# Destinations first, row loads on another queue, and later weight stores in a fused two-layer kernel with a mixture of experts

## The chip, the cores and the metric

The kernel runs on one core of a Trainium2 chip. The metric is device time in microseconds of one launch, lower is better, taken as the median of several runs. PE is the matrix engine, ACT, DVE and POOL are the scalar, vector and GpSimd engines, and SP is the engine that only issues transfers. All five run their own instruction streams and meet only through semaphores.

## The reference

Eight sequences of 256 tokens, 256 wide, pass four residual blocks. The second one, around which most of the change lies, is cut here to its core; the others stand in words.

```python
x = x + L0_attn(layernorm(x))      # 16 heads, linear attention with decay
# L0_ffn: 64 experts, 8 per token, capacity C = 2*N*8/64 = 512 rows for each expert
logits = x @ gate_w.T;  probs = softmax(logits);  scores, idx = top_k(probs, 8)
pos = arange(P) - starts[e_sorted];  valid = pos < C
xbuf = zeros((E, C, D)).at[e_sorted, pos].set(x[tok_sorted], mode='drop')
y = einsum('ecf,edf->ecd', silu(xbuf @ w_gate) * (xbuf @ w_up), w_down)
out = zeros((N, D)).at[tok_sorted].add(y[e_sorted, safe_pos] * (s_sorted * valid))
x = x + out
x = x + L1_attn(layernorm(x))      # 16 heads of 128, decay, RMS norm, sigmoid gate, output matrix
x = x + L1_ffn(layernorm(x))       # silu(x Wg) * (x Wu), then Wd, 1024 wide
```

## The kernel before, in words

Three stages follow one another.

**Routing.** A software pipeline runs over eight batches of 256 tokens (TB = 2 tiles of 128 rows). For each batch DVE takes the mean and variance of the attended rows (`a_stats2`), POOL takes the inverse square root (`rsqrt`), DVE scales the rows (`a_norm2`) into `xh2`, PE makes the gate's logits, DVE picks eight experts (`a_select`), ranks the tokens (`a_places`) and works out slots and weights (`a_slots1`, `a_slots2`, `a_slots3`). The last of these writes the destinations `scat`, and POOL then sends each tile's rows to `y_rows` in DRAM with one indirect transfer per tile and rank, 16 a batch. Batches 6 and 7 (`LATE`) are sent by column: `column(t, k)` counts a token's slots from the highest down, so expert k's rows can only lie in columns 0 to k, and expert k may start once columns 0 to k of both batches have landed (`a_column[k]`).

**Experts.** A loop over 64 experts. For each one POOL loads 512 rows from `y_rows` into one of two buffers `xg` (`load_rows`), SP loads the weights (`load_expert`, four homes) and stores the result (`store_expert`). PE transposes the rows (`b_trans`, L898), multiplies (`b_hidden`, L910, and `b_out`, L923); ACT and DVE split every operand into a high and a low part. Step e of PE is transposes of e+1, hidden of e, output of e-1. The first eight row loads stand in POOL's program between the columns of scatters (`load_early`), since POOL issues both.

**Layer 1.** POOL gathers the experts' rows for each sequence by rank (`gather_rows`, L676, the sequences 0 and 1 by the order FIRST_COMBINED), DVE adds them into X (`d_combine`, L1871), then normalises (`d_stats3`, `d_norm3`), PE transposes (`d_trans3`, L738) and makes the values (`d_values`, L992). PE goes through sequences in pairs; the pair's first half is normalised and started while the second half's rows are still being combined. The weights of layer 1 pass through a ring of five slots: SP loads a raw unit (`load_raw`), ACT writes its high part (`high_part`), DVE its low part (`low_split`), and SP stores the split unit to `wsplit` (`store_unit`), from which later pairs load it. Five units are split while the last experts run (`SPLIT_EARLY`); units five and six (the second and third head) are split by ACT inside `d_front` and right behind it.

SP's program is in order: a wait holds back all that stands behind it.

Of the kernel before, what the change touches and what calls it, by code (L numbers as in the profile page):

```python
# [112 lines left out]
def build(nc, x, consts, ids, w0, b0qk, b0v, w0out, b0out, slopes0, gatew, moe_in, moe_down,  # L113
          slopes1, w1, norm1, identity, out,
          xhat_rows, slot_ids, y_rows):
    with ExitStack() as ctx:
# [110 lines left out]
        slotf = take([TB, TOPK])  # L227
        eq = take([TB, TOPK, E])
# [54 lines left out]
        a_sel_steps a_ntop a_exp a_selb a_rank_ps a_pos_steps a_slot_steps a_scat low_rows_cleared third_rows_cleared last_rows_cleared  # L283
# [10 lines left out]
        b_rows = [sem(f"b_rows{i}") for i in range(2)]  # L294
        b_stored = [sem(f"b_stored{i}") for i in range(2)]
# [158 lines left out]
        def _(sp):  # L454
# [32 lines left out]

            def expert_step(e, s, home=None):
# [75 lines left out]
            sp.wait_ge(S["d_x3T"], 1)  # L564
# [41 lines left out]
        def _(pool):  # L606
# [32 lines left out]
            slots_known(pool, LATE[0])  # L639
            for k in range(3):  # L640
                scatter_column(pool, LATE[0], k)
            slots_known(pool, LATE[1])

            def load_rows(e, s):
                if not isinstance(e, int) or e >= B2:
                    pool.wait_ge(S["b_x_ps"], e - 1)
                    pool.wait_ge(b_rows[s], (e - s) * 8)
                    pool.sem_inc(S["pool_carrier"], 1)
# [3 lines left out]
            def load_early(e):  # L652
                column_sent(pool, e)
                load_rows(e, e % B2)

            scatter_column(pool, LATE[1], 0)
            early_sent(pool)
            for k in range(1, 3):
                scatter_column(pool, LATE[1], k)
                load_early(k - 1)  # L660
            for k in range(3, TOPK):
                scatter_column(pool, LATE[0], k)
                scatter_column(pool, LATE[1], k)
                load_early(k - 1)
            load_early(TOPK - 1)
            with pool.Fori(TOPK // B2, E // B2 - 2) as i:
# [66 lines left out]
        def _(pe):  # L733
# [159 lines left out]
            def b_trans(e, s):  # L893
                pe.wait_ge(b_rows[s], (e - s) * 8 + 16)
# [666 lines left out]
        def _(dve):  # L1561
# [192 lines left out]
            def turn(b, front, ahead, back):  # L1754
# [4 lines left out]
                if back:  # L1759
                    a_stats2(b - 1)  # L1760
# [432 lines left out]
```

## Time and profile before

| | us |
|---|---|
| median of 3 runs | 1369.07 (1368.24 to 1371.62) |
| profiled execution, its time | 1365.16 |
| profiled execution, its span | 1363.5 |
| PE busy | 1257.8 (92%) |
| DVE busy | 880.8 (65%) |
| ACT busy | 683.4 (50%) |
| POOL busy | 404.7 (30%) |

Busy time is a share of the span. PE's busy time holds slow stretches at the lower clock, so it is no measure of PE at its peak. The mean granted clock of the profiled execution was 0.975 of full speed. The stages, read from the timeline: routing until PE's first expert transposes at 233.54 us, experts until PE's last output product at 570.79 us, layer 1 from 588.71 us.

### The profile page before, as it was taken

To read this page: it belongs to the slowest core of one execution; us is meant where nothing else is said; L and a number is where in the kernel's file an instruction comes from. 1 tells how busy PE (TensorE), PEld (TensorE's weight loads), DVE (VectorE), ACT (ScalarE), POOL (GpSimd) and SP (SyncE) were. 2 spreads that over 40 slices of the span, in tenths; PEclk is the share of its full clock that TensorE was granted. 3 is DMA by queue.
4 is the path that set the end of the run, shared out by engine and by line. 5 is a ranking of instruction groups with operands and counts; after the bars stand their busy time and mean duration, and the time that the engine had idled before them with its cause. 6 is when DMAs were issued, how large, how long until landed. Compare 5 with 4: busy or idle time off the path is not lost.

```text
span 1363.5 us, 23973 instructions
## 1 busy us (share of the span) xinstructions
PE 1257.8 (92%) x7878; PEld 1065.4 (78%) x7878; DVE 880.8 (65%) x1922; ACT 683.4 (50%) x1361; POOL 404.7 (30%) x414
## 2 busy tenths in 40 slices
PE   4798883899999999779999999999999999999998
PEld 3566653688888888568888789888889898898887
DVE  4697874787777778835555348875258863565543
ACT  4232313566666667415454445565345664666432
POOL 1066777610111011653341303611206311011100
PEclk9999986999999999979999999999999999999999
DMA  8994234788888878865665685533656434433255
GB/s 305 420 377 150 97 123 150 240 275 295 265 261 263 271 257 291 268 221 187 233 226 185 218 307 182 205 110 108 217 186 216 169 111 153 156 131 117 91 203 186
DMA packets 79945, 287.24 MB, mean 211 GB/s; under 512 B 11888, under 2 KB 29040, under 8 KB 66928
## 3 DMA queue, kind: packets, MB, share of 16 engines
q1 hardware_dynamic: 57488, 216.86, 45.5%
q0 software_dynamic: 21504, 67.13, 14.8%
q10 hardware_dynamic: 864, 2.12, 0.4%
q8 instruction: 49, 0.80, 0.2%
q14 instruction: 40, 0.33, 0.1%
HBM read 172.81 MB, written 113.25 MB: 210 GB/s over the span
## 4 chain that ended last, share of the span: by engine, by line
PE 69%; DVE 9%; issue 8%; POOL 7%; ACT 4%; DMA 2%; another core or an unknown queue 1%; ACTq 0%; POOLq 0%; DVEq 0%; SPq 0%
PE bank L1001 14%; PE bank L910 12%; PE bank L1005 7%; PE bank L923 6%; PE bank L992 5%; POOL y_rows L578 5%; PE bank L1079 5%; PE bank L898 4%; PE bank L1125 3%; DVE layer_r L1630 2%; DVE X L1871 2%; PE bank L1061 2%; PE bank L1042 2%; PE bank L1065 2%; PE bank L1047 2%
## 5 line engine op out<-in xcount | busy, mean ns | idle before, releaser
L1001 PE MATMUL bank<-layer_r,ring 128*128 128x512 f32 x1024 | 287.7, 403 | 3.9 <-issue 2.3
L1001 PEld LDWEIGHTS bank<-layer_r,ring 128*128 128x128 f32 x1024 | 181.5, 189 | 36.6 <-issue 3.1
L724 POOL TENSOR_TENSOR layer1b<-layer1b 128x512 f32<-128x512 f32 x60 | 78.5, 1308 | 439.1 <-ACT layer1b L1504 439.1
L1630 DVE TENSOR_TENSOR layer_r<-layer1b,layer_r 128x512 fp32r<-128x512 f32 (+1 forms) x288 | 153.4, 556 | 73.9 <-ACT layer_r L1230 30.3
L910 PE MATMUL bank<-experts_r 128*96 128x512 f32 x768 | 194.8, 402 | 1.5 <-DVE experts_r L1836 1.5
L1005 PE MATMUL bank<-layer_r,ring 128*128 128x512 f32 x512 | 158.7, 391 | 0.0
L910 PEld LDWEIGHTS bank<-experts_r 128*96 128x96 f32 x768 | 121.6, 163 | 47.0 <-DVE experts_r L1836 1.7
L578 POOL DMA_INDIRECT y_rows<-layer0b x128 | 130.3, 1018 | 64.6 <-issue 55.3
L676 POOL DMA_INDIRECT rows<-y_rows,SLOT x104 | 107.8, 1037 | 35.6 <-issue 27.4
L1005 PEld LDWEIGHTS bank<-layer_r,ring 128*128 128x128 f32 x512 | 96.1, 188 | 21.7
L1230 ACT ACTIVATE layer_r<-layer1b 128x512 fp32r<-128x512 f32 x96 | 60.5, 630 | 101.2 <-DVE layer1b L1977 50.6
L649 POOL DMA_DIRECT2D experts<-y_rows x64 | 35.1, 548 | 252.4 <-PE bank L898 240.0
L1079 PE MATMUL bank<-ring,layer_r 128*128 128x256 f32 x768 | 107.0, 288 | 1.8 <-DVE layer_r L1630 1.5
L923 PEld LDWEIGHTS bank<-experts_r 96*128 96x128 f32 x768 | 100.1, 189 | 8.9 <-DVE experts_r L1854 1.6
L923 PE MATMUL bank<-experts_r 96*128 96x256 f32 x768 | 101.7, 281 | 1.4 <-DVE experts_r L1854 1.4
L1079 PEld LDWEIGHTS bank<-ring,layer_r 128*128 128x128 f32 x768 | 95.4, 190 | 3.3 <-DVE layer_r L1630 3.3
L992 PE MATMUL bank<-ring,layer_r 128*128 128x512 f32 x384 | 93.3, 399 | 0.7 <-DMA ring<-wsplit 0.5
L1230 ACT ACTIVATE experts_r<-experts 96x512 fp32r<-96x512 f32 x64 | 40.4, 631 | 103.6 <-DVE experts L1848 103.6
L1830 DVE TENSOR_TENSOR experts_r<-bank,experts_r 128x512 fp32r<-128x512 f32 x128 | 81.9, 680 | 15.4 <-ACT experts_r L1348 15.4
L1953 DVE TENSOR_TENSOR layer1b<-bank,D 128x256 f32<-128x256 f32 x128 | 54.0, 422 | 53.7 <-PE bank L1047 53.6
L1977 DVE SCALAR_TENSOR_TENSOR layer1b<-layer1b,bank 128x512 f32<-128x512 f32 x64 | 43.8, 685 | 67.0 <-ACT layer1b L1504 66.8
L992 PEld LDWEIGHTS bank<-ring,layer_r 128*128 128x128 f32 x384 | 72.2, 192 | 15.7 <-DVE layer_r L1630 1.0
(159 smaller groups left out, 2329.8 us busy)
## 6 DMA issues: line engine op xcount, KB each, us to landing
ring<-wsplit SPq DMA_DIRECT2D x64, 1024.0 KB, 4.8
y_rows<-D SPq DMA_DIRECT2D x32, 1024.0 KB, 38.3
experts<-y_rows POOLq DMA_DIRECT2D x64, 512.0 KB, 5.3
y_rows<-experts SPq DMA_DIRECT2D x64, 512.0 KB, 3.5
wsplit<-ring SPq DMA_DIRECT2D x20, 1024.0 KB, 4.8
ring<-wsplit SPq DMA_DIRECT2D x18, 768.0 KB, 5.2
experts<-in_moe_in SPq DMA_DIRECT2D x64, 192.0 KB, 4.8
raw<-in_w SPq DMA_DIRECT2D x20, 512.0 KB, 5.8
```

Of the source, the lines that this page charges most:

```text
L578: pool.indirect_dma_start(y_rows, bass.IndirectOffsetOnAxis(ap=scat[b % SENDS][:, c:c + 1].bitcast(U32), axis=0), xh2[b % SENDS][:, c // T ...
L676: pool.indirect_dma_start(gathered(gather_step(q, k), t), None, y_rows, bass.IndirectOffsetOnAxis(ap=SLOT[:, q, c:c + 1].bitcast(U32), axi ...
L724: pool.tensor_tensor(ssq, ssq, sq[h % 2], ALU.add).then_inc(S["d_ssq"], 1)
L910: ins = pe.matmul(bank[2 + 2 * s + w][0:FE, :], W[s][:, at:at + FE], x_[s][:, c, :], start=(n == 0), stop=(n == 3 * DC - 1))
L923: ins = pe.matmul(bank[6 + n][:, t * D:(t + 1) * D], h[s][0:FE, q * P:(q + 1) * P], W[s][0:FE, WE:], start=(k == 0), stop=(k == 2))
L992: ins = pe.matmul(bank[1 + n % 5][:, :], x_[:, c, t * P:(t + 1) * P], W[:, c * 512:(c + 1) * 512], start=(k == 0), stop=(k == 3 * DC - 1))
L1001: pe.matmul(o, high(unit)[:, c * step + at:c * step + at + P], x_[:, c, :], start=(c == 0 and x_ is hi), stop=False)
L1005: ins = pe.matmul(o, low(unit)[:, c * step + at:c * step + at + P], hi[:, c, :], start=False, stop=(c == DC - 1))
L1079: ins = pe.matmul(bank[6 + t // 2][:, t % 2 * D:(t % 2 + 1) * D], g[h % 2][:, t * P:(t + 1) * P], W[:, at:at + D], start=(h == 0 and t % 2 ...
L1230: nc.scalar.activation(dst, src, ACT.Copy).then_inc(S[done], 1)
L1630: return nc.vector.tensor_tensor(dst, src, hi.bitcast(F32), ALU.subtract)
L1830: nc.vector.tensor_tensor(xlo[s][:, c, :], bank[c][:, :], xhi[s][:, c, :].bitcast(F32), ALU.subtract).then_inc(S["b_xlo"], 1)
```

## The change

There are five edits. The first eight row loads move from POOL's queue to SP's, with semaphores of their own (`b_first_rows`), and POOL sends columns in plain order, both late batches for each k. The last batch's destinations come from a new function, `a_destinations`, ahead of the slots and weights: DVE marks the dropped choices, adds 65536 to their keys, sorts, and writes `scat`; `a_slots3` is left out for that batch. The last batch's mean, variance and scaling (`a_stats2`, `a_norm2`) move up into batch 6's slot computation. PE's code runs its first three expert pairs outside the loop, to wait on the new semaphores. And the stores of the five units split early, and the raw loads of units five and six, wait until sequence 1's last rows are combined.

```diff
             def expert_step(e, s, home=None):
                 if home is not None:
                     load_expert(e + HOMES, home, e + 1)
+                if isinstance(e, int) and e + 3 < TOPK:
+                    load_rows(e + 3)
                 store_expert(e - 1, 1 - s)
             for e in range(HOMES):
                 load_expert(e, e, 0)
+            early_sent(sp)
+            load_rows(0)
+            load_rows(1)
             load_expert(HOMES, 0, 1)
+            load_rows(2)
+            load_rows(3)
...
-                if e - 1 in SPLIT_EARLY:
+                if SPLIT_EARLY.get(e - 1, SLOTS) + 2 < SLOTS:
                     load_raw(SPLIT_EARLY[e - 1] + 2)
...
-            sp.wait_ge(S["d_x3T"], 1)
+            sp.wait_ge(S["d_comb_steps"], combined(1, TOPK - 1))
+            load_raw(SLOTS)
+            load_raw(SLOTS + 1)
             for n in range(len(UNITS)):
                 move_unit(n)
...
-            slots_known(pool, LATE[0])
-            for k in range(3):
-                scatter_column(pool, LATE[0], k)
-            slots_known(pool, LATE[1])
+            for k in range(TOPK):
+                for b in LATE:
+                    if k == 0:
+                        slots_known(pool, b)
+                    scatter_column(pool, b, k)
...
+            def a_destinations(b):
+                st = Steps(dve, S["a_dest_steps"], DEST_STEPS, 0)
+                dve.wait_ge(S["a_pos_steps"], (b + 1) * POS_STEPS)
+                st.done(nc.vector.tensor_tensor(dropped, sel, keep, ALU.subtract))
+                st.settled()
+                st.done(nc.vector.scalar_tensor_tensor(out=dropped, in0=dropped, scalar=DROPPED, in1=key,
+                                                       op0=ALU.mult, op1=ALU.add))
+                st.settled()
+                for t in range(TB):
+                    st.done(nc.vector.max(slotd[:, t, :], dropped[:, t, :]))
+                st.settled()
+                st.end()
+                nc.vector.tensor_scalar(scat[b % SENDS], slotd.rearrange("p a b -> p (a b)"), -1.0, None,
+                                        ALU.add).then_inc(S["a_scat"], 1)
...
+                    if b == NB:
+                        a_destinations(b - 1)
                     a_slots1(b - 1)
-                    a_slots2(b - 1)
-                    a_slots3(b - 1)
+                    if b == LASTB:
+                        a_stats2(b)
+                    a_slots2(b - 1, (lambda: a_norm2(b)) if b == LASTB else None)
+                    if b < NB:
+                        a_slots3(b - 1)
```

The first place is DVE at the end of the routing of batch 7, from the two products that end `a_places` on. Before:

```order
L1705 TENSOR_TENSOR layer0b<-layer0b 128x128
L1706 TENSOR_TENSOR layer0b<-layer0b 128x128
L1713 RECIPROCAL layer0b<-layer0b 128x2
L1717 MAX layer0b<-layer0b 128x8
L1718 SCALAR_TENSOR_TENSOR layer0b<-layer0b 128x64
...
L1722 TENSOR_TENSOR layer0b<-layer0b 128x1024
L1731 TENSOR_TENSOR layer0b<-layer0b 128x1024
L1733 TENSOR_REDUCE layer0b<-layer0b 128x16
L1741 TENSOR_SCALAR WGT<-layer0b 128x16
...
L1752 CAST layer0b<-layer0b 128x16
```

L1752 is the write of `scat`. Of the changed kernel, the same place:

```order
L1721 TENSOR_TENSOR layer0b<-layer0b 128x128
L1722 TENSOR_TENSOR layer0b<-layer0b 128x128
L1746 TENSOR_TENSOR layer0b<-layer0b 128x128
L1748 SCALAR_TENSOR_TENSOR layer0b<-layer0b 128x128
L1752 MAX layer0b<-layer0b 128x8 x2
L1755 TENSOR_SCALAR layer0b<-layer0b 128x16
L1729 RECIPROCAL layer0b<-layer0b 128x2
```

L1755 is now the write of `scat`; it stands four instructions behind the end of `a_places` instead of behind thirteen, among them three with 1024 elements.

The second place is POOL's queue between the last inverse square root of routing and the experts' loop: scatters (L578, `y_rows<-layer0b`) and row loads (L649, `experts<-y_rows`). Before:

```order
L578 DMA y_rows<-layer0b 32768x256 x15
L649 DMA experts<-y_rows 128x1024
L578 DMA y_rows<-layer0b 32768x256 x2
L649 DMA experts<-y_rows 128x1024
L578 DMA y_rows<-layer0b 32768x256 x4
L649 DMA experts<-y_rows 128x1024
...
L649 DMA experts<-y_rows 128x1024 x2
```

In the changed kernel the 37 scatters stand in one piece (L599), and two row loads, of experts 8 and 9, stand ahead of the loop (L673):

```order
L624 TENSOR_TENSOR rstd2<-var2,half 128x2
L599 DMA y_rows<-layer0b 32768x256 x37
L673 DMA experts<-y_rows 128x1024 x2
L678 UNCONDITIONAL_BRANCH
L678 ISA
```

The third place is SP around the end of the experts: stores of results (L485, L488 in the changed kernel), raw units (L504, L523) and stores of split units (L512, L531). Before:

```order
L485 DMA y_rows<-experts 128x1024 x2
L504 DMA raw<-in_w 128x1024
L485 DMA y_rows<-experts 128x1024 x2
L504 DMA raw<-in_w 128x1024
L485 DMA y_rows<-experts 128x1024 x2
L512 DMA wsplit<-ring 128x2048 x6
L504 DMA raw<-in_w 128x1024
```

In the changed kernel:

```order
L488 DMA y_rows<-experts 128x1024 x6
L523 DMA raw<-in_w 128x1024 x2
L531 DMA wsplit<-ring 128x2048 x6
L523 DMA raw<-in_w 128x1024
```

The two raw loads that stood between the stores of results now stand behind all of them, and behind the new wait.

## Rows read from the trace of the kernel before

**Rows 1.** Timeline, routing's end: start, length, engine, line, [idle before, releaser]
```profile
205.25 0.98 POOL L578 DMA_INDIRECT y_rows<-layer0b  x1 [0.30 <-issue]
...
207.46 0.72 POOL L603 TENSOR_TENSOR rstd<-var,half 128x2 f32<-128x2 f32 x1 [1.23 <-DVE var L1585]
...
216.39 0.28 DVE L1706 TENSOR_TENSOR layer0b<-layer0b 128x128 f32<-128x128 f32 x1
...
222.00 0.30 DVE L1752 CAST layer0b<-layer0b 128x16 int32<-128x16 f32 x1
```
**Rows 2.** Timeline, POOL: batch 7's first column to the row load of expert 6
```profile
223.18 1.59 POOL L578 DMA_INDIRECT y_rows<-layer0b  x1 [0.88 <-DVE layer0b L1752]
...
262.39 0.59 POOL L649 DMA_DIRECT2D experts<-y_rows  x1
```
**Rows 3.** Timeline, PE: the first experts
```profile
228.43 5.27 PE L745 MATMUL bank<-ident 128*128 128x128 f32 x28 [12.99 <-DMA y_rows<-layer0b]
...
255.71 1.42 PE L898 MATMUL bank<-ident,experts 128*128 128x128 f32 x8 [2.76 <-DMA experts<-y_rows]
256.78 4.38 PE L910 MATMUL bank<-experts_r 128*96 128x512 f32 x12
...
272.82 1.04 PE L898 MATMUL bank<-ident,experts 128*128 128x128 f32 x8
273.61 3.02 PE L910 MATMUL bank<-experts_r 128*96 128x512 f32 x12
...
277.90 1.04 PE L898 MATMUL bank<-ident,experts 128*128 128x128 f32 x8
```
**Rows 4.** The page's DMA issues: count, KB each, median us to landing
```profile
experts<-y_rows POOLq DMA_DIRECT2D x64, 512.0 KB, 5.3
y_rows<-experts SPq DMA_DIRECT2D x64, 512.0 KB, 3.5
raw<-in_w SPq DMA_DIRECT2D x20, 512.0 KB, 5.8
```
**Rows 5.** Windows: busy per engine, then PE clock, DMA share, GB/s
```profile
217.00:222.00 5.00, 0.00 (x0) 0.00 (x0) 4.79 (x12) 4.13 (x12) 3.78 (x5) 0.50 0.29 105
...
252.00:257.00 5.00, 2.24 (x17) 2.04 (x17) 3.07 (x5) 1.42 (x3) 4.08 (x5) 0.93 0.93 300
...
277.00:282.00 5.00, 5.00 (x33) 4.18 (x33) 4.24 (x9) 3.29 (x7) 0.54 (x1) 1.00 0.77 246
```
**Rows 6.** Timeline, POOL and DVE: gathers and combines before and during the stores
```profile
580.90 1.00 POOL L676 DMA_INDIRECT rows_first<-y_rows,SLOT  x1 [0.30 <-issue]
...
583.91 0.88 DVE L1871 SCALAR_TENSOR_TENSOR X<-rows_first,WGT,X 128x256 f32<-128x256 f32 x2 [1.94 <-DMA rows_first<-y_rows,SLOT]
...
595.09 1.01 POOL L676 DMA_INDIRECT rows_first<-y_rows,SLOT  x1 [0.30 <-issue]
...
602.86 0.88 DVE L1871 SCALAR_TENSOR_TENSOR X<-rows_first,WGT,X 128x256 f32<-128x256 f32 x2 [1.61 <-DMA rows_first<-y_rows,SLOT]
```
**Rows 7.** Timeline, SP and PE: unit stores, the values around the wait
```profile
590.24 30.77 SPq L512 DMA_DIRECT2D wsplit<-ring  x6
...
590.86 9.83 PE L992 MATMUL bank<-ring,layer_r 128*128 128x512 f32 x42 [0.15 <-DVE layer_r L1630]
606.86 1.12 PE L738 MATMUL bank<-ident,layer 128*128 128x128 f32 x4 [6.17 <-DVE layer L1593]
607.63 14.26 PE L992 MATMUL bank<-ring,layer_r 128*128 128x512 f32 x54
```
**Rows 8.** Windows with the same columns, during and after the unit stores
```profile
594.00:596.00 2.00, 2.00 (x10) 1.65 (x9) 0.88 (x2) 1.13 (x2) 1.70 (x2) 1.00 1.00 401
...
608.00:610.00 2.00, 2.00 (x6) 1.52 (x6) 0.69 (x1) 0.60 (x1) 1.70 (x2) 0.50 0.40 121
```
**Rows 9.** Timeline, ACT and DVE: what waits for the deferred transfers
```profile
618.35 1.05 ACT L1341 ACTIVATE ring<-raw 128x1024 fp32r<-128x1024 f32 x1
...
627.65 0.42 DVE L1953 TENSOR_TENSOR layer1b<-bank,D 128x256 f32<-128x256 f32 x1 [1.91 <-PE bank L1047]
```

More of the change, by code:

```diff
@@ L227, in build @@
         slotf = take([TB, TOPK])
+        slotd = take([TB, TOPK])
+        dropped = take([TB, E])
         eq = take([TB, TOPK, E])
@@ L294, in build @@
         b_rows = [sem(f"b_rows{i}") for i in range(2)]
+        b_first_rows = [sem(f"b_first_rows{i}") for i in range(2)]
         b_stored = [sem(f"b_stored{i}") for i in range(2)]
@@ L637, in _ @@
                 turn(b, b > 0, b > 1)
-            slots_known(pool, LATE[0])
-            for k in range(3):
-                scatter_column(pool, LATE[0], k)
-            slots_known(pool, LATE[1])
-            def load_rows(e, s):
[L645 to L648, printed above, removed]
+            for k in range(TOPK):
[3 more added lines that the diff above has]
+                    scatter_column(pool, b, k)
+            def load_rows(e, s):
+                pool.wait_ge(S["b_x_ps"], e - 1)
+                if isinstance(e, int) and e < TOPK + B2:
+                    pool.wait_ge(b_first_rows[s], (e - s) * 8)
+                else:
+                    pool.wait_ge(b_rows[s], (e - s - TOPK) * 8)
+                pool.sem_inc(S["pool_carrier"], 1)
                 pool.dma_start(xg[s], y_rows[bass.ds(e * CAP, CAP), :].rearrange("(p c) d -> p c d", c=CT)
                                ).then_inc(b_rows[s], 16)
[L652 to L666, printed above, removed]
+            for s in range(B2):
+                load_rows(TOPK + s, s)
+            with pool.Fori(TOPK // B2 + 1, E // B2 - 2) as i:
                 for s in range(B2):
@@ L939, in _ @@
             b_hidden(0, 0)
-            b_pair(0)
-            with pe.Fori(1, E // B2 - 1) as i:
+            for i in range(TOPK // B2 - 1):
+                b_pair(i)
+            with pe.Fori(TOPK // B2 - 1, E // B2 - 1) as i:
                 b_pair(i)
@@ L1724, in a_slots1, with a_slots2 @@
                 assert st.n == SLOT1_STEPS
-            def a_slots2(b):
+            def a_destinations(b):
[12 more added lines that the diff above has]
+                                        ALU.add).then_inc(S["a_scat"], 1)
+            def a_slots2(b, between=None):
                 st = Steps(dve, S["a_slot_steps"], SLOT_STEPS, b)
@@ L1732, in a_slots2 @@
                 st.settled()
+                if between:
+                    between()
                 st.done(nc.vector.tensor_reduce(wsum, eq.rearrange("p a b c -> p (a b) c"), AX, ALU.add))
@@ L1758, in turn @@
                     a_mask(b, 0)
-                if back:
+                if front and back:
                     a_stats2(b - 1)
@@ L1762, in turn @@
                     a_mask(b, 1)
-                if back:
+                if front and back:
                     a_norm2(b - 1)
@@ L2131 @@
 SEL_STEPS = 5
+DEST_STEPS = 4
 COMB_STEPS = TB * TOPK
```

14 lines of the change are left out of this document (12 added, 2 removed).

## The prediction

> **What bounds the kernel now.** I read the page first, then the chain of waits, then the timelines of the two places where that chain leaves PE. PE is busy 92% of the span; inside the experts' loop it runs without a gap, one expert each 277.90 - 272.82 = 5.08 us [rows 3], and from there on the chain follows PE almost to the end. It leaves PE twice for long. The first time is between routing and the experts: PE waits 12.99 us for the first column of scattered rows, and it is fed more slowly than it computes until expert 5, with a wait of 2.76 us for the rows of expert 4 [rows 3]. There POOL's queue sets the pace. The second time is in layer 1: PE waits 6.17 us for the second half of the first pair, whose rows are combined late [rows 7]. Whatever starts PE earlier at these places moves all that follows, since behind them PE is full.
>
> **Change 1, the last batch's scaling moves up.** DVE can take mean and variance as soon as the attended rows are there, now ahead of batch 6's long products. The inverse square root then waits for nothing but its place in POOL's queue, behind the scatter that ends at 205.25 + 0.98 = 206.23; it starts about 206.5 instead of 207.46 [rows 1]. That is 1.0 us for everything behind it. Batch 6's destinations are written later, by the moved work and its waits. But POOL comes to them only at 206.5 + 0.72 + 5 x 1.30 = 213.7, behind the five scatters that are left of batch 5 (1.30 is worked out below), so this costs nothing; were they later than that, each microsecond would count.
>
> **Change 2, destinations first.** Before, `a_places` ends at 216.39 + 0.28 = 216.67 and the destinations are written at 222.30, 5.6 us later [rows 1]. Now five small instructions stand between, a difference, a fused one, two sorts and the write. None is in the trace under that line; the nearest rows are 0.28 and 0.30 [rows 1], so 5 x 0.28 = 1.4 us. Gain 4.2. The first scatter of batch 7 follows the write by 0.88 us as before [rows 2]; POOL has by then sent column 0 of batch 6 and waits a little. Together the first column lands 5.2 us earlier: PE's warm-up matmuls start at 228.43 - 5.2 = 223.2 [rows 3]. The slots and weights of batch 7 now come behind, and DVE is free for the first expert at about the same time as before, ahead of the first transposes.
>
> **Change 3, row loads on SP, plain column order.** From 223.18 to 262.39 POOL issued 26 scatters with 6 row loads between them, each load 0.59 + 0.30 us with its gap [rows 2]. So one scatter costs (39.2 - 5.3) / 26 = 1.30 us, and a column of both batches, four of them, 5.2 us; before, a column with its load took 6.1, and load k stood behind column k+1. Now column k lands at 223.2 + 5.2 k, column 7 at 259.6. SP issues the load at once. SP has not loaded these rows before: the bounds are 3.5 us, a store of the same rows by SP, and 5.8 us, a raw load of the same size [rows 4]. I take 5.3, what POOL's own loads took, since data and buffer are the same. The transposes of expert 7 then start at 264.9. The compute side agrees: expert 2 at 223.2 + 10.4 + 5.3 = 238.9 and five steps of 5.08 give 264.3. Before they started at 272.82 [rows 3]. **Gain of changes 1 to 3: 7.9 us.**
>
> What is queued behind SP's new waits: the weights of expert 5 stand behind the load of expert 3, and the store of result e-1 behind the load of expert e+3. PE needs those weights only two steps, 10 us, later. The store of the first result stands behind the load of expert 4, but the buffer is wanted again by result 2, whose step waits for expert 4's rows itself, so SP has passed both by then. I cost them at nothing. From expert 8 POOL loads again, with the same distance to PE.
>
> The trace shows a reason to expect less. Scatters alone take 0.29 of the transfer engines' time, the steady experts' loop 0.77, and the stretch with both 0.93 [rows 5]. At the new pace both together would ask for 0.29 + 0.77 = 1.06, which stretches a column by 0.3 us, seven columns by 2.2. Further, a wait of 2.76 us was followed by a step at a lower clock, twelve matmuls in 4.38 instead of 3.02 us [rows 3]; one such step costs 1.4. With 5.8 us for the load and both of these the gain is 7.9 - 0.5 - 2.2 - 1.4 = 3.8. With 3.5 us for the load the rows would allow 1.8 more, of which full-speed compute takes nothing: expert 7 at 263.1, gain 9.7.
>
> The Trainium skill (DMA: Bandwidth & Descriptors, Issuing engines are not separate DMA queues) says that transfers issued by sync, scalar or gpsimd run on the same 16 engines and interleave, so another queue saves only the issue time. By that rule this edit is worth only the 0.89 us of each load on POOL, which is what my sum gives it, and the contention above is the risk. The Trainium skill's fit (DMA: Bandwidth & Descriptors, Anatomy of one DMA) would make a 512 KB load 2.0 + 1.2 = 3.2 us, an estimate, and the sum 2.1 us better; the measured 5.3 us of POOL's loads is used in its place.
>
> **Change 4, the stores wait.** SP began six stores of split units at 590.24 [rows 7], five of them at once, and the transfer engines stood at a share of 1.00 and 401 GB/s [rows 8]. In that time the last gathers of sequence 1 were issued: the last ended issue at 596.10 and its combine ran at 602.86, 6.8 us later. A gather just before the stores ended issue at 581.90 and was combined at 583.91, 2.0 us later [rows 6]. With the stores gone from there the last combine runs at 598.1. Gain 4.8, less than PE's wait of 6.17 [rows 7], so all of it counts; PE's remaining wait is 1.4 us. **And the clock:** behind the wait PE ran at a granted clock of 0.50 [rows 8], the lower of its two levels (1.2 GHz), and 54 matmuls took 14.26 us; the 42 of the same kind ahead of it took 9.83, or 0.234 each, which makes 12.6 for 54 [rows 7]. With a wait of 1.4 us behind ten busy ones I expect the clock to stay. Gain 1.6. Bounds for this change: 4.0 (a slower landing, clock still lost) and 6.4.
>
> Who waits for what is put off? The five stores and two raw loads are 6 MB, 15 us at 401 GB/s [rows 8], from 599 to 614 in old time less what was gained. The raw unit is wanted by ACT at 618.35 [rows 9], 12 us behind; it stands first and takes 5.8 [rows 4]. The gathers of sequence 2 now meet the stores instead; DVE had 1.91 us free before the first mask behind their combines [rows 9], so I cost them at nothing, at most 2.
>
> **Sum.** 7.9 + 4.8 + 1.6 = 14.3 us. The profiled execution took 1365.16, so its counterpart takes 1350.9. The median shown is 1369.07, 3.9 above that execution; I carry the difference to it: 1354.8.
>
> **Rivals.** *The transfer engines are the limit at the experts' start.* For it: 1.06 above, and rows loaded on one queue together with weights and stores. Against it: no result is stored before the first expert is through, some way into the stretch. Then the front gives 3.8 and the whole 10.2: 1358.9. *The stores hand the gain on.* The gathers of sequence 2 take 6.8 instead of 2.0 us, DVE's mask and with it PE come 2 us later, and the clock falls again: 7.9 + 4.8 - 2 = 10.7, 1358.4. *Slower.* The waits in SP's program push stores and weights behind columns, result buffers stay taken, and each of the first eight experts runs late. The front then loses its 7.9, and to end slower by 0.3% (4 us, about what a measurement of this kernel can tell from no change) it must lose 10 more on top of the gain of 6.4 at the stores: above 18 us over eight experts, 2.3 us each beyond the forecast. Then about 1374. The slack computed above speaks against it. *The edits do little*: the row load on SP takes as long as the former queueing and the combines are late for another reason, POOL's own pace; 1366. The rows of the uncontended gather speak against that.
>
> **How the numbers follow.** Forecast 0.6, transfer limit 0.17, gain handed on 0.13, little or nothing 0.05, slower 0.05. The forecast's own bounds are 9.7 + 6.4 = 16.1 (1353.0) and 3.8 + 4.0 = 7.8 (1361.3); I widen it by the 2 us that three runs scatter: 1351 to 1362.5. Faster by over 0.3% 0.91, within 0.3% 0.04, slower 0.05.
>
> **What the profile after would show.** Destinations written near 217; PE's warm-up near 223; transposes of expert 7 near 265, with waits before them under 1 us; the last combine of sequence 1 two microseconds behind its gather; PE's wait before the second half's transposes near 1.4 us and a clock of 1.00 behind it. The prediction is wrong if row loads on SP take over 7 us, if columns come slower than 5.5 us, or if DVE waits for sequence 2's rows.

## The result and the profile after

The changed kernel took 1354.84 us (median of 5, 1352.34 to 1358.90), the kernel before beside it 1368.24 (1365.19 to 1371.62): a ratio of 0.9906, 95% interval 0.9879 to 0.9933. The forecast was 1354.8. The gain beside it was 13.4 us, where 14.3 was forecast. The profiled execution took 1352.34, with a span of 1350.7, 12.8 below before.

The number agrees, and the sum behind it does not. A front gain of 7.9 was forecast, and the trace shows 2.9. The rest came from a larger gain at the stores and from 2.0 us that lie ahead of the first edited instruction. First PE at the first experts, the rows that answer to [rows 3]; start, length, engine, line, [idle before, releaser]:

```profile
219.33 5.42 PE L757 MATMUL bank<-ident 128*128 128x128 f32 x28 [7.20 <-DMA y_rows<-layer0b]
...
246.44 1.10 PE L913 MATMUL bank<-ident,experts 128*128 128x128 f32 x8 [2.19 <-DMA experts<-y_rows]
247.29 4.59 PE L925 MATMUL bank<-experts_r 128*96 128x512 f32 x12
...
261.23 1.97 PE L913 MATMUL bank<-ident,experts 128*128 128x128 f32 x8 [2.04 <-DMA experts<-y_rows]
262.85 3.83 PE L925 MATMUL bank<-experts_r 128*96 128x512 f32 x12
267.96 1.04 PE L913 MATMUL bank<-ident,experts 128*128 128x128 f32 x8
...
273.04 1.04 PE L913 MATMUL bank<-ident,experts 128*128 128x128 f32 x8
```

The warm-up starts 9.1 us earlier than in [rows 3], more than forecast. Seven experts later only 4.86 are left (expert 7 at 267.96, was 272.82): PE waited 2.77 us for the rows of expert 1 (not among the rows above), and 2.19 and 2.04 for those of experts 4 and 6, where the forecast had waits under 1 us, and two of its steps ran slowly (4.59 and 3.83 us instead of 3.02). Of the 4.86, 2.0 was there before the first edited instruction. DVE, the end of routing and batch 7's destinations:

```profile
199.61 1.23 DVE L1738 TENSOR_TENSOR layer0b<-layer0b 128x1024 f32<-128x1024 f32 x1
...
213.09 0.28 DVE L1722 TENSOR_TENSOR layer0b<-layer0b 128x128 f32<-128x128 f32 x1
...
214.44 0.18 DVE L1755 TENSOR_SCALAR layer0b<-layer0b 128x16 int32<-128x16 f32 x1
```

The first row is batch 6's long product, the last long operation ahead of all edits; before it stood at 201.60. I call its start the **entry** and measure the front from there to the transposes of expert 8: 277.90 - 201.60 = 76.3 us before, 273.04 - 199.61 = 73.4 after.

What held the columns is in POOL's row. POOL's scatters, with the DVE operations that ran beside them in a second fence:

```profile
240.13 2.72 POOL L599 DMA_INDIRECT y_rows<-layer0b  x1 [0.30 <-issue]
243.15 1.36 POOL L599 DMA_INDIRECT y_rows<-layer0b  x1 [0.30 <-issue]
244.82 0.97 POOL L599 DMA_INDIRECT y_rows<-layer0b  x1 [0.30 <-issue]
246.10 2.53 POOL L599 DMA_INDIRECT y_rows<-layer0b  x1 [0.30 <-issue]
...
255.33 1.71 POOL L599 DMA_INDIRECT y_rows<-layer0b  x1 [0.30 <-issue]
257.35 1.36 POOL L599 DMA_INDIRECT y_rows<-layer0b  x1 [0.30 <-issue]
```

```profile
240.78 1.22 DVE L1586 TENSOR_TENSOR D<-D,layer0a 128x1024 f32<-128x1024 f32 x1
...
243.12 0.54 DVE L1875 TENSOR_TENSOR experts_r<-experts,experts_r 128x384 fp32r<-128x384 f32 x1
...
246.23 0.41 DVE L1881 TENSOR_TENSOR experts_r<-experts,experts_r 96x256 fp32r<-96x256 f32 x1
246.56 1.22 DVE L1586 TENSOR_TENSOR D<-D,layer0a 128x1024 f32<-128x1024 f32 x1
...
254.98 1.21 DVE L1586 TENSOR_TENSOR D<-D,layer0a 128x1024 f32<-128x1024 f32 x1
```

A scatter takes 0.97 us of POOL, with 0.30 to the next, and some take 1.4 to 2.7. L1586 is the causal mask of layer 1's decays, four products of two inputs in SBUF, one in each of DVE's first four expert steps. Each of the three longest scatters ends 0.85 us behind such a product: 240.13 + 2.72 = 242.85 against 240.78 + 1.22 = 242.00, and likewise 248.63 against 247.78 and 257.04 against 256.19. The two of 1.36 us end 0.85 us behind the shorter two-input product L1875 (244.51 against 243.66).

At the stores both forecast effects came. POOL's last gather of sequence 1, DVE's combine, PE's second half, and SP's stores, which answer to [rows 6, 7]:

```profile
588.21 1.01 POOL L688 DMA_INDIRECT rows_first<-y_rows,SLOT  x1 [0.30 <-issue]
```

```profile
591.08 0.88 DVE L1910 SCALAR_TENSOR_TENSOR X<-rows_first,WGT,X 128x256 f32<-128x256 f32 x2 [1.87 <-DMA rows_first<-y_rows,SLOT]
...
611.75 0.88 DVE L1910 SCALAR_TENSOR_TENSOR X<-rows,WGT,X 128x256 f32<-128x256 f32 x2 [1.88 <-DMA rows<-y_rows,SLOT]
614.09 0.42 DVE L1992 TENSOR_TENSOR layer1b<-bank,D 128x256 f32<-128x256 f32 x1 [0.19 <-PE bank L1063]
```

```profile
565.63 1.69 PE L938 MATMUL bank<-experts_r 96*128 96x256 f32 x12 [1.45 <-DVE experts_r L1893]
...
582.16 0.66 PE L750 MATMUL bank<-ident,layer 128*128 128x128 f32 x4 [1.58 <-DVE layer L1609]
...
595.09 0.66 PE L750 MATMUL bank<-ident,layer 128*128 128x128 f32 x4 [0.94 <-DVE layer L1609]
595.50 12.84 PE L1008 MATMUL bank<-ring,layer_r 128*128 128x512 f32 x54
609.02 1.20 PE L1017 MATMUL bank<-layer_r,ring 128*128 128x512 f32 x4 [0.69 <-ACT layer L1433]
```

```profile
592.97 14.47 SPq L531 DMA_DIRECT2D wsplit<-ring  x6
```

The combine runs 1.86 us behind the end of its gather's issue (6.8 before), PE waits 0.94 us (6.17), and the 54 matmuls take 12.84 (14.26). The windows before and during the deferred stores, with a granted clock of 1.00 in both (columns as in [rows 5]):

```profile
588.00:590.00 2.00, 2.00 (x11) 1.65 (x10) 0.88 (x2) 0.60 (x1) 1.01 (x1) 1.00 0.28 78
596.00:598.00 2.00, 1.97 (x9) 1.28 (x9) 0.69 (x1) 0.98 (x2) 1.70 (x2) 1.00 1.02 334
```

The transfer engines have a share of 0.28 when the last gathers run, and the stores fill them from 592.97 on. The next gathers then meet the stores, and DVE waits 1.88 us at 611.75. Its next product of L1992 still waits 0.19 us for PE, so PE lost nothing.

### The profile page after: what moved, and what is told of

Its sections match the earlier page's. It is cut to its first block, busy times and chain, and to the rows that moved or that the text cites. A ratio compares the mean times of both kernels' runs of the same rounds, so it can differ in the third digit from the quotient of the medians.

```text
span 1350.7 us, 23953 instructions
## 1 busy us (share of the span) xinstructions
PE 1256.0 (93%) x7878; PEld 1064.2 (79%) x7878; DVE 882.5 (65%) x1926; ACT 683.8 (51%) x1361; POOL 403.6 (30%) x406
## 4 chain that ended last, share of the span: by engine, by line
PE 68%; DVE 9%; issue 8%; POOL 7%; ACT 4%; DMA 2%; another core or an unknown queue 0%; ACTq 0%; POOLq 0%; SPq 0%; DVEq 0%
PE bank L1017 13%; PE bank L925 12%; PE bank L1021 7%; POOL y_rows L599 6%; PE bank L938 6%; PE bank L1008 5%; PE bank L1095 5%; PE bank L913 4%; PE bank L1141 3%; DVE layer_r L1646 2%; DVE X L1910 2%; PE bank L1077 2%; PE bank L1058 2%; PE bank L1081 2%; PE bank L1063 2%
## 5 line engine op out<-in xcount | busy, mean ns | idle before, releaser
L1017 PE MATMUL bank<-layer_r,ring 128*128 128x512 f32 x1024 | 287.8, 403 | 3.9 <-issue 2.2
L1017 PEld LDWEIGHTS bank<-layer_r,ring 128*128 128x128 f32 x1024 | 181.5, 189 | 36.7 <-issue 3.0
L599 POOL DMA_INDIRECT y_rows<-layer0b x128 | 132.0, 1031 | 62.3 <-issue 55.6
L938 PEld LDWEIGHTS bank<-experts_r 96*128 96x128 f32 x768 | 100.1, 189 | 8.9 <-DVE experts_r L1893 1.6
L673 POOL DMA_DIRECT2D experts<-y_rows x56 | 30.4, 543 | 251.0 <-PE bank L913 241.1
L938 PE MATMUL bank<-experts_r 96*128 96x256 f32 x768 | 101.7, 281 | 1.4 <-DVE experts_r L1893 1.4
L1869 DVE TENSOR_TENSOR experts_r<-bank,experts_r 128x512 fp32r<-128x512 f32 x128 | 81.9, 680 | 10.2 <-ACT experts_r L1364 10.2
L1992 DVE TENSOR_TENSOR layer1b<-bank,D 128x256 f32<-128x256 f32 x128 | 54.0, 422 | 51.9 <-PE bank L1063 51.9
```

Source lines behind the costliest of these rows:

```text
L599: pool.indirect_dma_start(y_rows, bass.IndirectOffsetOnAxis(ap=scat[b % SENDS][:, c:c + 1].bitcast(U32), axis=0), xh2[b % SENDS][:, c // T ...
L938: ins = pe.matmul(bank[6 + n][:, t * D:(t + 1) * D], h[s][0:FE, q * P:(q + 1) * P], W[s][0:FE, WE:], start=(k == 0), stop=(k == 2))
L1017: pe.matmul(o, high(unit)[:, c * step + at:c * step + at + P], x_[:, c, :], start=(c == 0 and x_ is hi), stop=False)
L1869: nc.vector.tensor_tensor(xlo[s][:, c, :], bank[c][:, :], xhi[s][:, c, :].bitcast(F32), ALU.subtract).then_inc(S["b_xlo"], 1)
```

## The experiments

Every profiled execution is read in four stretches: entry; entry to expert 8; expert 8 to PE's last expert product (L938 above); from there to the first L1017. "Rest" is what is left of the span. Each row is one execution; the ratios are of several.

| kernel | entry | to expert 8 | experts | to L1017 | rest | ratio to before, 95% |
|---|---|---|---|---|---|---|
| before | 201.60 | 76.3 | 292.9 | 51.8 | 740.9 | 1 |
| changed | 199.61 | 73.4 | 292.6 | 43.4 | 741.7 | 0.9906 (0.9879 to 0.9933) |
| stores late alone | 201.37 | 77.1 | 292.9 | 44.5 | 742.3 | 0.9951 (0.9934 to 0.9968) |
| front alone | 199.35 | 77.8 | 292.9 | 52.7 | 741.4 | 0.9985 (0.9969 to 1.0001) |
| first results small | 199.84 | 77.1 | 292.6 | 43.6 | 742.7 | 0.9915 (0.9889 to 0.9941) |
| masks left out | 199.67 | 69.9 | 292.6 | 43.2 | 741.6 | 0.9892 (0.9876 to 0.9908) |
| masks twice | 199.11 | 81.9 | 292.9 | 45.6 | 742.2 | 0.9974 (0.9961 to 0.9988) |
| one input | 205.74 | 70.3 | 292.6 | 44.1 | 741.7 | 0.9904 (0.9876 to 0.9932) |
| routing's product | 200.96 | 78.0 | 292.6 | 44.6 | 741.3 | 0.9933 (0.9913 to 0.9952) |
| DVE's part alone | 200.94 | 74.2 | 292.6 | 51.8 | 741.5 | 0.9991 (0.9975 to 1.0008) |
| raw loads early | 200.77 | 75.3 | 294.1 | 44.6 | 742.5 | 0.9951 (0.9934 to 0.9968) |
| masks late | 201.08 | 71.5 | 297.1 | 44.4 | 745.3 | 0.9932 (0.9912 to 0.9951) |
| masks late, column early | 205.27 | 68.9 | 297.1 | 43.6 | 741.3 | 0.9937 (0.9914 to 0.9960) |
| masks by head, column early | 199.99 | 70.5 | 294.1 | 45.0 | 741.3 | 0.9905 (0.9887 to 0.9923) |

**Which half brings what.** Stores late alone: the kernel before, with only these edits.

```diff
-                if e - 1 in SPLIT_EARLY:
+                if SPLIT_EARLY.get(e - 1, SLOTS) + 2 < SLOTS:
                     load_raw(SPLIT_EARLY[e - 1] + 2)
...
-            sp.wait_ge(S["d_x3T"], 1)
+            sp.wait_ge(S["d_comb_steps"], combined(1, TOPK - 1))
+            load_raw(SLOTS)
+            load_raw(SLOTS + 1)
```

> The kernel before with only the stores of the five split units and the raw loads of units five and six put off. Theory (the parts add up, and the stores are most of the gain): PE's wait before the second half's transposes falls from 6.2 to about 1 us and the clock behind it stays at 1.00, together 7 us, and the gathers behind the last results start 1 to 1.5 us earlier because the raw loads are gone: 8 to 8.5 us faster, ratio about 0.994. Rival (the sum as predicted): 6.4 us, since the raw loads were costed at nothing. Other rival (the gain at the stores hung on the earlier start of the stage): under 5 us.

Front alone: the changed kernel with the same edits undone.

> The changed kernel with the old placing of unit stores and raw loads. Theory (the transfer engines limit the columns): transposes of expert 7 start only 3 to 4 us earlier relative to the end of routing's batch 6, so 3 to 5 us faster, ratio about 0.997. Rival (the trace of the changed kernel caught an unlucky start and the predicted 7.9 us hold on the median): ratio about 0.994.

The late stores alone took 1359.16 against 1366.14, a gain of 6.7 us (4.4 to 9.0); the front alone 1365.43, and its ratio gives 2.0 us (-0.1 to 4.2). So the front alone is not told apart from no change. The terms of the prediction were 6.4 and 7.9. The two ratios multiply to 0.9936, just above the interval of the changed kernel. In the trace of the front alone, expert 8 comes 77.8 us behind the entry, no better than before.

**Transfers or DVE.** First results small: the first five results are stored with 16 of their 128 partitions, so that an eighth of those bytes moves while scatters, row loads and weights share the engines.

```diff
             def store_expert(e, s):
...
+                if isinstance(e, int) and e < 5:
+                    sp.dma_start(y_rows[bass.ds(e * CAP, 16 * CT), :].rearrange("(p c) d -> p c d", c=CT),
+                                 yo[s][0:16]).then_inc(b_stored[s], 16)
+                    return
```

> The changed kernel, but the first five experts' results are stored for 64 of their 512 rows only, so the output is not complete; 2.2 MB less traffic while columns are scattered. Theory (the transfer engines limit): POOL's long scatters of 2.5 to 2.7 us shrink to 1.0 to 1.4, columns land within 2.5 to 3 us of their issue instead of 3.4 to 4.7, and expert 7's transposes start 3 to 4 us earlier than in the changed kernel. Rival (something else holds POOL, such as DVE's products on wide tiles that run at the same moments): POOL's long scatters stay, expert 7 moves by under 1 us.

Masks left out:

```diff
-                    if isinstance(i, int) and i < 2:
-                        decay(D1, "decay1_exp", None, range(e - 1, e))
```

> The changed kernel without DVE's four products of 128x1024 that apply the causal mask to layer 1's decay during experts 1 to 4, so the attention of layer 1 is left unmasked. Theory (the transfer engines limit): POOL's scatters of 2.5 to 2.7 us stay and expert 7 moves by under 1 us. Rival (DVE's wide products hold up POOL's descriptor writing; they run at 240.8, 246.6 and 255.0 us, just where the three longest scatters lie): these scatters fall to 1.0 us, and expert 7's transposes come 3 to 4 us earlier.

With fewer bytes the hold stayed: four scatters still took 2.53 to 2.59 us, and expert 8 came at 77.1. Without the masks no scatter from 240 us on took over 1.22, and expert 8 came 69.9 us behind the entry. POOL in the kernel without masks, at the place where one took 2.53:

```profile
247.09 0.97 POOL L599 DMA_INDIRECT y_rows<-layer0b  x1 [0.30 <-issue]
248.37 0.97 POOL L599 DMA_INDIRECT y_rows<-layer0b  x1 [0.30 <-issue]
```

Windows of the first experts, of the changed kernel and then of the one without masks (busy time of PE, PEld, DVE, ACT, POOL, then PE's clock, DMA share, GB/s):

```profile
242.00:262.00 20.00, 15.20 (x84) 12.12 (x83) 15.24 (x24) 8.46 (x18) 13.66 (x11) 0.89 0.79 259
```

```profile
242.00:262.00 20.00, 15.96 (x98) 12.89 (x97) 12.43 (x23) 10.32 (x23) 10.56 (x11) 1.00 0.90 309
```

The transfer engines were at a share of 0.79, where the rival had them full. With the masks gone they carried 309 instead of 259 GB/s in the same window, so they had room for more. The mean hides bursts: the scatters' time from issue to landing did grow, as is told further down.

**Is it the mask, and what of it.** Masks twice: the same product of the same inputs once more, written to a scratch area, ahead of each mask.

```diff
                     if isinstance(i, int) and i < 2:
+                        dve.wait_ge(S["decay1_exp"], e)
+                        nc.vector.tensor_tensor(eq.rearrange("p a b c -> p (a b c)").rearrange(
+                            "p (h s) -> p h s", h=4), D1[:, 4 * (e - 1):4 * e, :],
+                            causal.unsqueeze(1).broadcast_to([P, 4, SEQ]), ALU.mult)
                         decay(D1, "decay1_exp", None, range(e - 1, e))
```

> The changed kernel with each of the four mask products preceded by a second product of the same two inputs, shape and length that writes to a scratch area. Theory (a product of two inputs in SBUF holds POOL while it runs): long scatters grow from 2.5 to 2.7 us to 3.7 to 3.9, the last scatter starts up to 4 x 1.2 us later, the transposes of expert 8 start 76 to 78 us behind batch 6's long product instead of 73.4, and the time is 2 to 4 us above the changed kernel. Rival (the long scatters have another cause that falls in the same places): they stay at 2.5 to 2.7, and the time is the same within 1 us.

One input: each mask replaced by a product with a constant.

```diff
-                        decay(D1, "decay1_exp", None, range(e - 1, e))
+                        dve.wait_ge(S["decay1_exp"], e)
+                        mk = D1[:, 4 * (e - 1):4 * e, :]
+                        nc.vector.tensor_scalar(mk, mk, 1.0, None, ALU.mult)
```

> The changed kernel with each of the four mask products replaced by a product with the constant 1.0 of the same 128x1024 elements (the masking is left out, so the decays of layer 1 stay unmasked). If it is the second input in SBUF that holds POOL, no scatter beside them takes over 1.4 us, and expert 8 starts 70 us behind batch 6's long product. If any long operation of DVE that reads and writes SBUF does, the scatters beside them are stretched by its duration and expert 8 starts above 72.

Routing's product: each mask replaced by the product of two inputs that routing uses.

```diff
-                        decay(D1, "decay1_exp", None, range(e - 1, e))
+                        nc.vector.tensor_tensor(eq, eq, prob.unsqueeze(2).broadcast_to([P, TB, TOPK, E]), ALU.mult)
```

> The changed kernel with each of the four mask products replaced by routing's own 128x1024 product of two inputs in SBUF, on routing's buffers (the masking is left out; the products' values are used by nothing). In routing a scatter beside such a product took 0.97 us. If the form decides, no scatter beside them takes over 1.4 us here either. If it is two inputs in SBUF at this place of the program, with the operations of DVE right ahead, the long scatters of 2.5 us come back and expert 8 starts 72 us or more behind batch 6's long product.

With the second product, POOL and DVE:

```profile
247.66 3.66 POOL L599 DMA_INDIRECT y_rows<-layer0b  x1 [0.31 <-issue]
```

```profile
247.79 0.41 DVE L1881 TENSOR_TENSOR experts_r<-experts,experts_r 96x256 fp32r<-96x256 f32 x1
248.12 1.22 DVE L1927 TENSOR_TENSOR layer0b<-D,layer0a 128x1024 f32<-128x1024 f32 x1
249.25 1.21 DVE L1586 TENSOR_TENSOR D<-D,layer0a 128x1024 f32<-128x1024 f32 x1
```

Four scatters grew to 3.66 to 3.81 us, one product more, and again end 0.85 us behind the last (251.32 against 250.46). Expert 8 came 81.9 us behind the entry and the kernel took 1362.62: more than I expected on both counts, since PE's waits for rows grew to 5.11 and 3.51 us and the twelve matmuls behind each took 3.6 instead of 3.02. Routing's product brought the 2.53 back (three scatters held, 78.0). The one-input product takes 0.68 to 0.70 us instead of 1.22. POOL and DVE there:

```profile
252.78 1.15 POOL L599 DMA_INDIRECT y_rows<-layer0b  x1 [0.30 <-issue]
```

```profile
252.41 0.68 DVE L1928 TENSOR_SCALAR D<-D 128x1024 f32<-128x1024 f32 x1
```

The three scatters that started beside these took 1.05 to 1.17 us, and expert 8 came at 70.3, as the first expectation had it. But this does not show that a single input leaves POOL alone. All three end 0.84 to 0.86 us behind the product (252.78 + 1.15 = 253.93 against 252.41 + 0.68 = 253.09), just as beside the mask. They are held as fully, only for a shorter time: they started 0.37 to 0.49 us behind the start of a product of 0.7. So a second input is not needed for a hold; what the run changed is its length.

Routing follows the same rule. Over the fourteen traces 29 scatters started inside a two-input product of 128x1024 elements with 0.13 us or more left to run, 23 of them beside routing's form, and all ended 0.84 to 0.87 us behind it. A reduction of the same 128x1024 elements, with one input in SBUF, does not hold one; in the changed kernel's routing:

```profile
206.40 0.98 POOL L599 DMA_INDIRECT y_rows<-layer0b  x1 [0.30 <-issue]
```

```profile
205.65 1.21 DVE L1767 TENSOR_REDUCE layer0b<-layer0b 128x16 f32<-128x1024 f32 x1
```

This scatter ended at 207.38, where 0.85 behind the reduction would be 207.71. A scatter that starts while one of the holding products runs is held until it ends, and on through products that follow without a gap.

The Trainium skill (SBUF — State Buffer, "SBUF: two separate sides") says that DVE and GpSimd share a pair of ports as an exclusive lock, and that GpSimd cannot write the descriptors of its transfers while DVE runs an operation in a two-port mode. DVE operations with two inputs in SBUF take the lock, by the same section, only against a GpSimd operation that reads SBUF. The runs agree in that the hold ends with DVE's operation and doubles with it, and is not relieved by fewer bytes in flight. They do not show which kind of hold this is: a scatter reads its destinations from SBUF, and whether that read or the writing of descriptors waits, no run separates. Nor does a run show in which mode the one-input product ran.

**DVE's part alone.** The kernel before with changes 1 and 2 only: destinations ahead of the slots, scaling moved up.

```diff
+                    if b == NB:
+                        a_destinations(b - 1)
                     a_slots1(b - 1)
...
```

> The kernel before with DVE's part alone (changes 1 and 2): scaling earlier, destinations first. POOL keeps its old order and its row loads, the stores stay where they were. By the prediction's terms everything behind moves by 5.2 us: warm-up near 223, transposes of expert 8 at 272.7, 71 us behind batch 6's long product, time near 1361. Rival (what moves the columns earlier brings them under DVE's masks, and stretched scatters eat the gain as they did with the row loads on SP): expert 8 at 75 to 76 us behind the product, time 1365 to 1366.

It took 1364.83, a ratio of 0.9991: 1.2 us, which is not told apart from nothing. In the trace expert 8 came at 74.2, 2.1 earlier than before, and not the 5.2 that the terms gave. One scatter took 2.52 here too. The warm-up began at 225.02, with POOL's row loads still between the columns.

**Raw loads early.** The changed kernel with the two raw loads back in the experts' loop.

```diff
-                if SPLIT_EARLY.get(e - 1, SLOTS) + 2 < SLOTS:
+                if e - 1 in SPLIT_EARLY:
...
-            load_raw(SLOTS)
-            load_raw(SLOTS + 1)
```

> The changed kernel with the two raw loads back in the experts' loop, the stores left late. Theory from the trace: POOL's gather next to the last result's store waits about 2.1 us again instead of 0.6, layer 1 starts 1.4 us later behind the experts, about 1356.3. Rival (the raw loads cost nothing in either place, as the prediction had it): 1354.8.

It took 1358.94. The stretch that should show the loads is 44.6 us, inside the 43.2 to 45.6 of all kernels with late raw loads, so the 1.4 us is not shown there. The timed ratio of 0.9951 does lie above that of the changed kernel (0.9906), and the intervals just miss each other. The one trace puts the difference elsewhere: its front was slower (75.3) and the experts took 1.5 us longer. Whether the raw loads matter stays open.

**A better place for the masks.** Masks late: the four products at experts 53 to 56. Column early: one scatter of column 1 fills POOL's 1.68 us of waiting for the destinations.

```diff
-                    if isinstance(i, int) and i < 2:
-                        decay(D1, "decay1_exp", None, range(e - 1, e))
+                    if isinstance(i, int) and E // B2 - 6 <= i < E // B2 - 4:
+                        decay(D1, "decay1_exp", None, range(e - (E - 11), e - (E - 11) + 1))
```

> The changed kernel with DVE's four mask products moved from experts 1 to 4 to experts 53 to 56. Theory (the products hold POOL's scatters): no scatter of the last two batches above 1.41 us, the last of them starts near 253.7 instead of 257.35, the transposes of expert 8 start 70 us behind batch 6's long product, as with the products left out, and the time is about 1351. Rival (it was the missing work and not its place, or the products now press on the end of the experts' loop): the front gains its 3.5 us and the end gives it back, about 1355.

```diff
-                    scatter_column(pool, b, k)
+                    scatter_column(pool, b, k, range(1, TB) if (b, k) == (LATE[0], 1) else range(TB))
+                    if (b, k) == (LATE[0], 0):
+                        scatter_column(pool, b, 1, range(1))
```

> As with the masks late, and in addition one scatter of column 1 is sent ahead of the wait for batch 7's destinations, where POOL stands idle for 1.68 us. Theory: every column from 1 on lands 1.3 us earlier, the transposes of expert 8 start 68.7 us behind batch 6's long product, and the time is 1.3 us below the kernel with late masks alone, about 1349.5. Rival: PE's own compute and its lower clock set the pace from expert 3 on, and the two kernels take the same, about 1351.

The front behaved (71.5 and 68.9, no scatter above 1.5 from 240 us on), but both took 1357.3, for the experts now need 297.1 us instead of 292.6. At those steps no idle time of DVE hides its 1.2 us. (The first of the two also has 745.3 us behind L1017, some 3.5 more than the others; that was not looked into.) PE with the masks late:

```profile
529.51 1.09 PE L913 MATMUL bank<-ident,experts 128*128 128x128 f32 x8 [1.81 <-DVE experts_r L1869]
```

So the masks went into the idle 0.3 us of each steady step, one head at a time, with the column early:

```diff
                     b_gate_up(e + 1, 1 - s, homes[1 - s])
+                    if isinstance(e, int) and E - 27 <= e < E - 11:
+                        h = e - (E - 27)
+                        dve.wait_ge(S["decay1_exp"], h // 4 + 1)
+                        nc.vector.tensor_tensor(D1[:, h, :], D1[:, h, :], causal[:, :], ALU.mult)
                     b_mul(e, s)
...
-                    if isinstance(i, int) and i < 2:
-                        decay(D1, "decay1_exp", None, range(e - 1, e))
```

> One scatter of column 1 ahead of the wait, as in the run before, and the masks cut into sixteen products of one head (128x256), one in each of the experts 37 to 52, where DVE stands idle for 0.3 us behind its third operation. Theory: expert 8 starts 69 us behind batch 6's long product, as there; from expert 8 to the end of the experts 292.6 us, as in the changed kernel, instead of the 297.1 that late masks of full width took; with 44 us to layer 1's first output and 741.6 us behind it, and the product near 201, a span near 1348 and a median near 1350. Rival (0.3 us of idle time is not enough for a product of 0.3 us): each of the sixteen steps is 0.1 to 0.3 us longer, expert 8 to the end takes 294 to 297, and the median is 1352 to 1355.

DVE and PE in those steps:

```profile
440.95 0.54 DVE L1877 TENSOR_TENSOR experts_r<-experts,experts_r 128x384 fp32r<-128x384 f32 x1
441.41 0.41 DVE L1924 TENSOR_TENSOR D<-D,layer0a 128x256 f32<-128x256 f32 x1
```

```profile
443.00 1.04 PE L915 MATMUL bank<-ident,experts 128*128 128x128 f32 x8
448.07 1.04 PE L915 MATMUL bank<-ident,experts 128*128 128x128 f32 x8
...
557.18 4.57 PE L927 MATMUL bank<-experts_r 128*96 128x512 f32 x12 [1.49 <-DVE experts_r L1877]
```

The steps stay at 5.07 us, so the masks are hidden, and the front took 70.5. The 1.5 us above 292.6 is the last row, the last hidden product at the lower clock (4.57 instead of 3.02). The kernel took 1352.55 against 1366.11, a ratio of 0.9905. That is the ratio of the changed kernel (0.9906): it is not shown to be faster, though in its one trace the front is.

## Why the prediction was right in its number and wrong in a step

**Changes 1 and 2, the first column.** Right in kind, and better than forecast. The destinations took 0.18 + 214.44 - (213.09 + 0.28) = 1.25 us (1.4 forecast); the warm-up moved by 9.1, of which 2.0 were in the entry already, so 7.1 instead of 5.2. Of the 1.9 above, 0.6 is a hold that was there before and is gone: the first scatter took 1.59 us [rows 2] and now takes 0.97.

**Change 3, the step that failed.** "Now column k lands at 223.2 + 5.2 k" took POOL's pace and the landing as constants. SP, which issues each row load when its column has landed, shows when that was:

```profile
219.28 5.67 SPq L497 DMA_DIRECT2D experts<-y_rows  x2
...
263.38 0.33 SPq L497 DMA_DIRECT2D experts<-y_rows  x1
```

Column 7 landed at 263.4 and not at 259.6; (263.38 - 219.28) / 7 = 6.3 us a column, where 5.2 was forecast and 5.5 the limit named. The same rows without the masks:

```profile
219.38 5.68 SPq L497 DMA_DIRECT2D experts<-y_rows  x2
...
257.57 0.42 SPq L497 DMA_DIRECT2D experts<-y_rows  x1
```

That is (257.57 - 219.38) / 7 = 5.5 us a column. Seven columns at the forecast pace would have taken 36.4 us; they took 7.7 more, in two parts. POOL started the last scatter of column 7 at 257.35, 40.6 us behind that of column 0 at 216.77, which is 4.2 more and comes from the holds. And that last scatter landed 6.0 us after its start (263.38 - 257.35), where that of column 0 had taken 2.5 (219.28 - 216.77): 3.5 more. The time from issue to landing (least, median, most) of the changed kernel's scatters, those from 216 to 232 us and those from there on:

```profile
DMA to landing us min/median/max: 2.4/2.4/4.1
```

```profile
DMA to landing us min/median/max: 2.5/4.3/6.6
```

The sum had no term for a landing that grows; only its lower bound allowed 2.2 us for crowded transfers. Without the masks the last scatter took 3.7 us to land.

My pace of 1.30 us a scatter took the holds for constant. They depend on where the scatters fall: the scatters from 212 us on are held for 3.0 us in all in the trace of the kernel before, for 4.0 in that of the stores late alone, with the same front, and for 5.3, 6.2, 8.0 and 4.1 in the four traces with the new front and the masks in place. Without masks it is 1.1, and most of the forecast front gain is there, 76.3 - 69.9 = 6.4 us. That kernel's ratio of 0.9892 is 14.8 us, but its interval overlaps that of the changed kernel, so the gain from leaving the masks out is shown by its trace and not by the times.

**The size is not stable.** Four kernels with the same front and masks took 73.4, 77.8, 77.1 and 75.3 us to expert 8, mean 75.9; two with the old front 76.3 and 77.1, mean 76.7. The 2.9 us of the changed kernel's trace is the best of four, and the mean difference is 0.8; the timed runs of the front alone say 2.0 (-0.1 to 4.2). Where the scatters fall against four DVE products decides much of it.

**The rival on transfer engines** predicted a loss of this size with a time of 1358.9. As the cause of the long scatters it is refuted: a mean share of 0.79 instead of 1.06, the same holds with fewer bytes, 0.90 reached once the masks were gone. The longer landing above fits it, and how much of that is crowding on the transfer engines was not separated. Its slow steps at the lower clock did occur, two of them. **Row loads on SP** took 3.9 us (median of eight), well under the limit of 7. The 5.3 taken was the median of all 64 of POOL's loads; six of the early ones, before the change, took 3.8 to 5.8, median 4.0. The load of expert 7 took 4.0, 1.3 less than forecast, which hid part of the loss at the columns: its rows were issued 3.8 us behind the forecast, and its transposes started 267.96 - 264.9 = 3.1 behind it. On SP's queue a load was hardly faster.

**Change 4.** The mechanism was right, and both terms were a little small: 4.8 became 11.77 - 6.55 = 5.2, for the second half moved by 606.86 - 595.09 and the first by 588.71 - 582.16; the clock's 1.6 became 1.8: L1017 moved by 622.58 - 609.02 = 13.56, 1.8 more than the second half. Both together were forecast at 6.4, measured 7.0 in the trace, and the stores alone gave 6.7 on the median. The trace's stretch shrank by 8.4: the other 1.4 is the first half's transposes, which came 582.16 - 565.63 = 16.5 us behind the experts' last product instead of 588.71 - 570.79 = 17.9. The forecast had no term for it, and its cause is open. DVE did wait for sequence 2's rows, the sign I had named for the rival that hands the gain on, but the combine had enough lead and PE did not lose it.

**Why the number was met.** The span fell by 12.8: 2.0 in the entry, 2.9 in the front, 0.3 in the experts, 8.4 to L1017, less 0.8 behind it. Forecast was 14.3 = 7.9 + 6.4. The 2.0 I put down to chance: over the fourteen traces the entry lies between 199.1 and 205.7 us, with the same code ahead of it, but no kernel was traced twice. An early entry and an early start of layer 1 made up for a front that fell short; that 1354.84 meets 1354.8 is luck. The parts timed alone give 8.7 us and a time near 1359.5 beside a kernel before at 1368.24. A repeat of this comparison may well land higher than 1354.8.

## What to carry to other kernels

A gain on GpSimd's queue of transfers has to be laid against VectorE's program: list the long operations that will run beside the denser stretch, because some of them hold an indirect transfer for as long as they run. Here those were products of two inputs in SBUF and a product of one input with a constant, while a reduction was not. Move such work to steps with idle time on VectorE, in pieces no longer than that idle time. And measure a stage from a fixed instruction of unchanged code; the spread in the stage ahead of it here was as large as the terms under dispute.

## What the hardware showed that was not expected

- A scatter of 0.97 us took 2.5 to 2.7 beside one 1.22 us product with two inputs in SBUF, and 3.7 to 3.8 beside two, always ending 0.85 us behind the product.
- A one-input product of the same 128x1024 elements took 0.68 to 0.70 us instead of 1.22, and held a scatter by the same rule, to 0.84 to 0.86 us behind its end; a reduction of 1.21 us did not hold one.
- In routing a scatter that started 0.09 us ahead of a two-input product took 0.97, while at the experts one that started 0.65 us ahead of the mask, with a short two-input product (L1881) between, was held throughout. Four scatters that started 0.01 to 0.05 us behind the start of a short two-input product were not held, and the product took longer instead (L1875 0.62 instead of 0.55). What decides at a scatter's start was not found.
